# Moving each unit of a depthwise-convolution kernel in 16 pieces instead of four

### Which function is being tuned?

```python
# x: (16, 112, 112, 256) f32, kernel: (3, 3, 256, 1) f32
def _gn(v, G=32, eps=1e-5):
    g = v.reshape(B_, H_, W_, G, C_ // G)
    m = jnp.mean(g, axis=(1, 2, 4), keepdims=True)
    s = jnp.var(g, axis=(1, 2, 4), keepdims=True)
    return ((g - m) / jnp.sqrt(s + eps)).reshape(v.shape)

xq = ste_sign(_gn(x))          # +1 or -1: only the sign of x - mean(group) matters
kq = ste_sign(kernel)
out = x + depthwise_conv_3x3(xq, kq, padding='SAME')
```

### Which lines change?

One constant goes from 4 to 16. A piece is then seven columns (784 runs of 512 bytes, 392 KB) and not 28 (3,136 runs, 1568 KB). A refilled unit takes 16 stores and 16 loads where it took four and four, with 16 waits for a store's completion where there were four. The order is the same: one store is ahead of the load that waits. The semaphores for stored pieces go from 12 to 48, and the semaphore of a slot's loads is waited for at 256 instead of 64 for each round. Bytes, length of the runs and all work on the other engines stay as they were. The first piece of the first unit, which is loaded ahead of the taps, is a quarter as large.

```diff
 SLOTS = 3
-CHUNKS = 4
+CHUNKS = 16
 CW = W // CHUNKS
 FIRST_CHUNKS = 1
 STORE_LEAD = 1
```

### What did one profiled run look like?

One profiled execution on the slowest core, in us unless ns is written; L12 is line 12 of the kernel. 1 busy time (PEld: TensorE's weight loads), 2 busy tenths in 40 slices (PEclk: granted clock), 3 DMA queues, 4 the chain that ended last, 5 costly groups with the idle time before them and its releaser, 6 DMA issues.

```text
span 1523.7 us, 32179 instructions
## 1 busy us (share of the span) xinstructions
PE 1310.0 (86%) x12800; PEld 1298.3 (85%) x12800; DVE 903.2 (59%) x1062; ACT 530.1 (35%) x1281; POOL 4.2 (0%) x18
## 2 busy tenths in 40 slices
PE   0999989979987889798799879898987998798992
PEld 0999989979987889798799879898987998798992
DVE  6666656646654556466766556565655665465661
ACT  0443434333342333333233333333332334233340
POOL 1000000000000000000000000000000000000000
PEclk9999989988986989698879969897888898788996
DMA  9999999999999999999999999999999999999997
GB/s 223 232 261 277 281 262 282 271 274 278 264 282 268 257 282 277 281 281 276 271 281 276 299 270 289 266 269 283 277 288 271 272 278 287 275 273 275 284 268 213
DMA packets 807521, 414.20 MB, mean 272 GB/s; under 512 B 4236, under 2 KB 807052, under 8 KB 807388
## 3 DMA queue, kind: packets, MB, share of 16 engines
q1 hardware_dynamic: 807388, 412.09, 110.0%
HBM read 206.55 MB, written 205.52 MB: 270 GB/s over the span
## 4 chain that ended last, share of the span: by engine, by line
DMA 54%; SPq 27%; PE 14%; issue 2%; ACT 1%; DVE 1%; ACTq 0%
DMA out_dram<-slots 48%; SPq L130 16%; PE conv L259 13%; SPq L134 10%; DMA slots<-x_dram 6%; ACT unread L211 1%; PE averages L237 1%; SPq L160 1%; DVE slots L317 0%; DVE bands L276 0%; SPq L168 0%; SPq L139 0%; ACTq L210 0%; ACT stats L203 0%
## 5 line engine op out<-in xcount | busy, mean ns | idle before, releaser
L259 PE MATMUL conv<-signs,bands 112*128 112x112 fp8e4 x12288 | 1292.2, 281 | 5.9 <-issue 5.9
L259 PEld LDWEIGHTS conv<-signs,bands 112*128 112x128 fp8e4 x12288 | 1255.1, 119 | 8.4 <-issue 8.3
L317 DVE TENSOR_TENSOR slots<-slots,conv 112x896 f32<-112x896 f32 x512 | 556.8, 1088 | 450.8 <-PE conv L259 450.1
L211 ACT ACTIVATE unread<-slots 112x896 uint8<-112x896 f32 x512 | 481.8, 942 | 211.2 <-DMA slots<-x_dram 210.9
L307 DVE TENSOR_SCALAR signs<-slots,stats 112x896 fp8e4<-112x896 f32 x512 | 348.4, 681 | 128.4 <-ACT stats L203 128.4
L203 ACT COPY stats<-averages 112x2 f32<-112x2 f32 x256 | 41.0, 160 | 742.5 <-PE averages L237 742.5
L237 PEld LDWEIGHTS averages<-stats,averager 112*112 112x112 f32 x512 | 84.8, 210 | 187.3 <-ACT unread L211 117.2
L237 PE MATMUL averages<-stats,averager 112*112 112x2 f32 x512 | 84.9, 235 | 178.3 <-ACT unread L211 148.1
L211 ACT ACTIVATION_READ_ACCUMULATOR unread<-slots 112x1 f32 x512 | 96.0, 187 | 0.0
L300 DVE TENSOR_TENSOR bands<-mask,pattern 112x672 uint32<-112x672 uint32 x32 | 25.9, 850 | 0.0
L279 DVE TENSOR_SCALAR bands<-bands 112x6144 f32<-112x6144 f32 x1 | 3.4, 3359 | 11.1 <-DMA bands<-kern_dram 11.1
(11 more groups left out here) (5 smaller groups left out, 0.5 us busy)
## 6 DMA issues: line engine op xcount, KB each, us to landing
slots<-x_dram SPq DMA_DIRECT2D x128, 1568.0 KB, 14.6
out_dram<-slots SPq DMA_DIRECT2D x128, 1568.0 KB, 14.4
bands<-kern_dram SPq DMA_DIRECT2D x6, 126.0 KB
bands<-kern_dram SPq DMA_DIRECT2D x2, 84.0 KB
bands<-kern_dram SPq DMA_DIRECT2D x2, 42.0 KB
```

The source lines that it names most:

```text
L211: nc.scalar.activation(unread[:, g % 2, :, :], slots[:, slot, :, g * GC:(g + 1) * GC], ACT.Copy, accum_out=stats[:, slot, g:g + 1]).then_i ...
L259: product = nc.tensor.matmul(sums_to[:, c, 0:W], bands[:, at:at + FULL], signs[:, g % SIGN_BUFS, dw:dw + W, c], start=dw == 0, stop=dw == ...
L317: nc.vector.tensor_tensor(here, here, buffer[0:H, :, 0:W].rearrange("p c w -> p w c"), ALU.add).then_inc(added, 1)
```

### How long did it take before?

| What | Before |
|---|---|
| measured time, median | 1515.55 us |
| span of the profiled execution | 1523.7 us |
| TensorE matmuls busy | 1310.0 us (86%) |
| VectorE busy | 903.2 us (59%) |
| ScalarE busy | 530.1 us (35%) |
| DMA engines' mean busy share, in 39 of 40 slices | 9 tenths or more |
| HBM read and written | 206.55 MB and 205.52 MB, 270 GB/s over the span |
| chain that ended last | DMA 54%, SyncE's queue 27%, TensorE 14% |
| SyncE waited for a store's completion ahead of a load | 168.8 us in 58 waits |
| SyncE waited for the last add of a unit | 33.2 us in 7 waits |
| last add began, and took | 1494.24 us, 1.09 us |

### What did the forecast say?

The prediction took the data queue to bound the kernel, with TensorE's 1310 us close behind. From 1515 us it took off 52 for finer mixing and added 93 for the short queue: 1556, predicted as 1555 us, range 1450 to 1670.

### Did it help?

The edit cost 7.0% of the run time.

The kernel takes 1622.59 us (two runs, 1616.27 and 1628.91) where it took 1515.55: 1.0704 times as long, with a 95% interval of 1.0637 to 1.0771, or 107 us more. The profiled execution has a span of 1627.2 us.

A forecast was written before the change was run, and what follows sets the result against it.

The forecast's parts named there:

- the thin queue: Queue while SyncE waits: only one load and one store left when a store completes, costing 93 us over 464 cycles.
- The gain: At turn ends: quarter pieces shorten the loads-only stretch, saving 1.8 us a turn, 52 us over 29 refilling turns.
- Finer mixing of loads and stores saves 52 us: At turn ends: the 11 us with only loads left shrinks to some 3 us, saving 52 us over 29 turns.
- step from 228 to the mean of 272: At turn ends: 11 us of loads at 228 GB/s would run at the mean of 272, saving 1.8 us a turn.
- From a store's completion to new data it takes 2.7 us, and the queue holds 2.95 us of work: Each cycle's wait: reaction of 2.7 us plus skew, against 803 KB left, 2.95 us at 272 GB/s.
- 0.2 us are lost in each of 464 cycles, 93 us: Each of 29 x 16 cycles: an estimated 0.2 us lost as reaction about equals what the queue holds, 93 us.
- skew of the engines: Queue's 16 engines don't finish together; added to the 2.7 us reaction without a size.
- SyncE's own program was put at nothing: SyncE's program: the sum had no term for its loop; about 0.4 us to issue was counted in the reaction.
- The way to the other side: Queue: reaction stays hidden, only finer mixing of reads and writes remains, about 1460 us; faster by over 2% had chance 0.28.
- The two forces: Queue: finer mixing of reads and writes gains 52 us; less work queued while SyncE reacts loses 93 us.

### Why the prediction had the direction right and the size wrong

Predicted were 1555 us, 40 us more than before, in a range of 1450 to 1670; measured were 1622.6 us, 107 more. The time lies in the range, but the forecast increase is less than half of the real one. Of the 67 us that were missing, 52 are the cost of SyncE's program as a loop, for which the sum had no term, and 22 are the thin queue, priced at 93 us and measured at 115. The gain was 59 us instead of 52, which takes 7 back.

Three words are used below. A turn is SyncE's work on one unit; a cycle is one wait, one load and one store of it. Starved time is time in which the DMA rate lay under 150 GB/s, each slice of 0.5 us counted by what it lacked to the mean of the other slices.

**The main cause, stated outright.** A load waits for its own piece's store, and only one further store is given to the queue ahead of that wait. With a piece of 401 KB instead of 1.6 MB the queue has too little left to work on while SyncE reacts, and it runs dry. With 16 pieces and two stores ahead instead of one the kernel took 1486.2 us instead of 1622.6, and with four ahead 1496.8. Both are faster than the kernel before, by 1 to 2%. So 16 pieces do not by themselves make the kernel slower than four; with so little ahead of the wait they do.

**The parts add up, run by run.**
- Transfers of a quarter in the old order with the old waits and no loop: 1515.1 to 1542.1 us, +27.
- Single alternation of loads and stores in place of groups of four, with two stores ahead (so the waits change too) and no loop: 1542.1 to 1456.2 us, -86.
- One store ahead instead of two, no loop: 1456.2 to 1571.1 us, +115.
- SyncE's program as a loop: 1571.1 to 1622.6 us, +52.

The last two shares depend on the order in which they are taken: with the loop kept, one store ahead instead of two costs 136 us (1486.2 to 1622.6), and with two stores ahead the loop costs 30 (1456.2 to 1486.2).

The first part takes a kernel without a loop beside the old one, which has one; the old one without its loop wasn't run. Its trace has 7 us of starved time at most and its jumps took under 0.3 us each, so little is likely to hide there.

**"Finer mixing of loads and stores saves 52 us": nearly right in size, partly by luck, for a gain that has two sides.** The kernel before ran at 228 GB/s where only loads were left. Alternation gave 86 us and the smaller transfers took 27 back: net 59 us. The rate of the flowing queue rose from 278 to 293 GB/s. The prediction had no term for the price of smaller transfers. Its step from 228 to the mean of 272 gave less than the 86 us of the alternation; the mean contains the slow stretches. The two errors nearly cancelled.

The Trainium skill, "DMA: Bandwidth & Descriptors", section "Rules for kernel authors", asks for at least 1 MiB in a transfer for full bandwidth. The runs agree by 27 us for 392 KB against 1568 KB in the old order, and disagree as to what is best: at 392 KB, alternated, with two stores ahead and no loop, the kernel was the fastest of all, 1456.2 us.

**"From a store's completion to new data it takes 2.7 us, and the queue holds 2.95 us of work": right for an ordinary cycle.** The trace after shows a store into an empty queue landing in 3.48 us, 2.1 of them latency, and 0.68 us from a completion until the next store is issued. The same page of the Trainium skill, section "Anatomy of one DMA", gives about 2.0 us of fixed cost, fitted for GpSimd's path, most of it the completion; by 3.48 less 1.4 us of data, the trace of SyncE's path agrees.

**"0.2 us are lost in each of 464 cycles, 93 us": near in size, but wrong in where the loss lies.** By its own two figures, 2.7 against 2.95 us, a cycle would lose nothing, but for a skew of the engines to which it gave no size; the 0.2 us were an estimate, and that their sum came near the 115 us is partly luck. It took all cycles as alike, and they are not. The lead of one store isn't kept across the end of a turn. While SyncE waits for a unit's last store, one load of 401 KB, 1.4 us of work, is all that is left, and the next turn starts with two stores alone. In the kernel without a loop the 27 turn ends between 100 and 1380 us cost 2.1 us of starved queue each, 57 of its 92 us. The other cycles lost under 0.1 us each: there the queue did nearly cover the reaction. The whole term came to 115 us where it said 93, by the kernels with one and with two stores ahead and no loop (1571.1 and 1456.2 us).

**SyncE's own program was put at nothing: the step that failed, 52 us.** The sum took SyncE to cost what it did before, but for the wait. With its loop written out, and nothing else changed, the kernel took 1571.1 us instead of 1622.6, an increase of 56 us over the kernel before, not far from the 40 forecast. Four times as many transfers make the loop's body about four times as long. After each of its 8 jumps back the trace shows 3.4 to 3.8 us in which SyncE issues nothing; in the kernel before, each jump took under 0.3 us. From one turn's first store to the next one's, the eight turns with a jump took 53.7 us in mean and 19 others 49.2, so in that trace the jumps took some 36 us. The Trainium skill, "Runtime: NRT & Kernel Launch", section "Instruction fetch mechanics", says that a taken branch to code outside the two loaded pages must fetch it by DMA before going on. The traces agree: the instruction queue moved 52 packets after the change, 9 before it and 16 with the loop written out. How long a loop may be, no run here shows. The other part fits the address arithmetic, which without a loop is gone: completion to the next store's issue fell from 0.68 to 0.38 us, and turns without a jump from 49.2 to 47.9 us. How the 52 us divide between the two is known only roughly, about half and half, as these traces are of executions that lie 73 us apart and not 52.

**The way to the other side** was named as 1460 us, if the reaction stays hidden. The kernel in which it mostly does, two stores ahead and no loop, took 1456.2 us. The two forces were the right ones; a third, SyncE's loop, was missing, and the thin queue was priced somewhat low.

**What stays open.** Why smaller transfers cost 27 us in a full queue is not shown. The queue counted 1.5% more packets (819,676 against 807,388), and 27 us are 1.8% of the time, which fits but isn't proof. The small transfers also left less in the queue: SyncE waited for no store there, yet a load landed 6.9 us after its issue, where it was 14.6 us before.

### What carries over to other kernels?

When a transfer waits for the completion of another, look at what is left in the queue at that moment, in microseconds of work, and compare it with latency plus issue (here 2.1 us and up to 0.7 us). Do so at the ends of turns and at the start of the next as well, for that is where the lead is lost. If pieces are made smaller, raise the number that is ahead with them: here 16 pieces went from 107 us slower to 29 us faster by that one constant. And count the instructions of the engine that issues: a loop body that grows with the pieces may pay at each jump (here less than 0.3 us became 3.4 to 3.8).

### What did the runs show of the hardware?

- Loads and stores in the same queue were faster together than apart. With loads only the rate was 220 to 244 GB/s; in the kernel after, stores only, at the end, ran at 255 to 299; just after a change from loads to stores it reached 337 to 347.

The first and the third figure come from the kernel with 16 pieces in groups of four. The second is read here, for the kernel after from 1580 to 1628 us in slices of 1.2 us, where the last unit's stores start behind the gap:

```profile
GB/s 260 254 250 252 272 283 274 269 259 251 238 288 294 274 196 14 0 91 239 273 286 283 299 273 284 281 283 265 270 258 277 284 278 279 275 288 255 41 0 0
```

- The queue held a limited amount, but not the same number of bytes for both sizes. Where SyncE was held back by it, transfers of 1568 KB landed 14.4 us after issue, about 3.9 MB at 272 GB/s; those of 392 KB in groups of four landed after 6.9 us (loads, no loop), about 1.9 MB. By that estimate, some five small pieces stand in the queue, however many more the program would give it, which may be why four stores ahead (1496.8 us) did no more than two (1486.2 us).
- The pause after a jump was longer beside a fuller queue: 3.4 to 3.8 us with one store ahead, 3.1 to 5.6 us with two, 5.4 to 7.3 us in groups of four. So the full queue didn't hide it: 25 us of starved time behind the jumps remained there, against 37 us.
